# First stage of a two-layer decoder: one semaphore for each quarter of x, statistics taken quarter by quarter

### What does this kernel compute?

```python
def _layernorm(x, axis=-1, eps=1e-05):
    m = jnp.mean(x, axis=axis, keepdims=True)
    v = jnp.var(x, axis=axis, keepdims=True)
    return (x - m) / jnp.sqrt(v + eps)
...
x = x + _L0_attn_ref(_layernorm(x, axis=-1), ...)
x = x + _L0_xattn_ref(_layernorm(x, axis=-1), ctx_1024, ...)
x = x + _L0_ffn_ref(_layernorm(x, axis=-1), ...)
x = x + _L1_attn_ref(_layernorm(x, axis=-1), ...)
x = x + _L1_xattn_ref(_layernorm(x, axis=-1), ctx_1024, ...)
x = x + _L1_ffn_ref(_layernorm(x, axis=-1), ...)
```

### Which lines change?

Each quarter of x counts up a semaphore of its own. VectorE waits for one quarter at a time and takes the statistics and the aggregation of its 8 tiles. GpSimd waits for the 8 aggregations of a quarter, and copies, adds and takes the power for its 8 columns. The transfers, their order and the end of the stage stay as they are.

```diff
-        x_loaded = Tally(nc, "ld_x_loaded", 0)
+        PARTS = 4
+        n = B // PARTS
+        x_loaded = [Tally(nc, f"ld_x_loaded{q}", 0) for q in range(PARTS)]
...
-            for q in range(4):
-                n = B // 4
+            for q in range(PARTS):
                 sp.dma_start(st.x[:, q * n * D:(q + 1) * n * D].rearrange("p (n d) -> p n d", n=n),
-                             io["x"].rearrange("(n p) d -> p n d", p=P)[:, q * n:(q + 1) * n, :]).then_inc(x_loaded.sem, 16)
+                             io["x"].rearrange("(n p) d -> p n d", p=P)[:, q * n:(q + 1) * n, :]).then_inc(x_loaded[q].sem, 16)
...
         def _(dve):
-
-            dve.wait_ge(x_loaded.sem, 64)
-            for b in range(B):
-                dve.bn_stats(raw[:, b, :], st.x[:, b * D:(b + 1) * D]).then_inc(stats_ready.sem, 1)
-            dve.wait_ge(stats_ready.sem, B)
-            for b in range(B):
-                dve.bn_aggr(mv[:, b, :], raw[:, b, :]).then_inc(aggr_ready.sem, 1)
+            for q in range(PARTS):
+                dve.wait_ge(x_loaded[q].sem, 16)
+                for b in range(q * n, (q + 1) * n):
+                    dve.bn_stats(raw[:, b, :], st.x[:, b * D:(b + 1) * D]).then_inc(stats_ready.sem, 1)
+                dve.wait_ge(stats_ready.sem, (q + 1) * n)
+                for b in range(q * n, (q + 1) * n):
+                    dve.bn_aggr(mv[:, b, :], raw[:, b, :]).then_inc(aggr_ready.sem, 1)
...
             pool.memset(mhalf[:, :], -0.5).then_inc(half_ready.sem, 1)
-            pool.wait_ge(aggr_ready.sem, B)
-            pool.tensor_copy(st.mean[0][:, :], mv[:, :, 0])
-            pool.tensor_scalar(var[:, :], mv[:, :, 1], EPS, None, ALU.add).then_inc(var_ready.sem, 1)
-            pool.wait_ge(var_ready.sem, 1)
-            pool.wait_ge(half_ready.sem, 1)
-            pool.tensor_tensor(st.rstd[0][:, :], var[:, :], mhalf[:, :], ALU.pow).then_inc(var_ready.sem, 1)
+            for q in range(PARTS):
+                part = slice(q * n, (q + 1) * n)
+                pool.wait_ge(aggr_ready.sem, (q + 1) * n)
+                pool.tensor_copy(st.mean[0][:, part], mv[:, part, 0])
+                pool.tensor_scalar(var[:, part], mv[:, part, 1], EPS, None, ALU.add).then_inc(var_ready.sem, 1)
+                pool.wait_ge(var_ready.sem, 2 * q + 1)
+                pool.wait_ge(half_ready.sem, 1)
+                pool.tensor_tensor(st.rstd[0][:, part], var[:, part], mhalf[:, part], ALU.pow).then_inc(var_ready.sem, 1)
```

### What did one profiled run look like?

One profiled execution on the slowest core, in us unless ns is written; L12 is line 12 of the kernel. 1 busy time (PEld: TensorE's weight loads), 2 busy tenths in 40 slices (PEclk: granted clock), 3 DMA queues, 4 the chain that ended last, 5 costly groups with the idle time before them and its releaser, 6 DMA issues. The chain is left out here.

```text
span 3300.5 us, 48907 instructions
## 1 busy us (share of the span) xinstructions
PE 2701.9 (82%) x15158; PEld 1851.4 (56%) x15167; DVE 1633.5 (49%) x3642; ACT 1022.8 (31%) x2340; POOL 901.2 (27%) x943
## 2 busy tenths in 40 slices
PE   3999999889897456898888888878989870299998
PEld 1555555667676233566666656546767660166665
DVE  3666566445455888444555544543445434122222
ACT  0222222335353344232332222214545420022222
POOL 2433444222221233222322211122121203422222
PEclk9999999899998778788887779988999965599999
DMA  3000000100000000100000000000000064222222
GB/s 95 1 0 0 0 0 0 54 14 7 14 7 17 0 0 0 34 0 0 0 0 0 0 13 0 0 10 11 6 13 8 5 184 174 74 46 45 45 46 35
DMA packets 69207, 79.29 MB, mean 24 GB/s; under 512 B 7456, under 2 KB 64032, under 8 KB 69152
## 3 DMA queue, kind: packets, MB, share of 16 engines
q1 hardware_dynamic: 49088, 54.27, 5.4%
q0 software_dynamic: 13296, 17.77, 3.3%
q10 hardware_dynamic: 6768, 6.56, 0.6%
HBM read 47.11 MB, written 31.46 MB: 24 GB/s over the span
## 5 line engine op out<-in xcount | busy, mean ns | idle before, releaser
L501 POOL TENSOR_TENSOR self_kbd<-self_kT,weights_even 128x1280 f32<-128x1280 f32 x64 | 184.1, 2894 | 114.1 <-ACT self_kT L745 95.5
L2152 POOL DMA_INDIRECT out<-tile_result,tile_home x71 | 110.5, 1557 | 324.8 <-DVE tile_result L2254 319.8
L1310 POOL TENSOR_TENSOR perf_f<-perf_f,perf_floor 128x512 f32<-128x512 f32 x128 | 132.9, 1038 | 225.0 <-ACT perf_f L1482 225.0
L773 ACT ACTIVATE mask_sc<-mask_wide_bank,mask_mx 128x128 f32<-128x128 f32 x512 | 146.9, 385 | 120.5 <-DVE mask_mx L894 120.5
L773 ACT ACTIVATE cross_sc<-cross_wide_bank,cross_mx 128x128 f32<-128x128 f32 x512 | 146.8, 384 | 85.8 <-DVE cross_mx L894 85.7
L1374 PE MATMUL perf_wide_bank<-weights_odd,perf_qk 128*128 128x512 f32 x256 | 165.7, 748 | 3.0 <-DVE perf_f L1543 2.3
L2229 DVE TENSOR_TENSOR tile_y<-tile_silu,tile_up_bank 128x512 f32<-128x512 f32 x71 | 48.9, 688 | 229.3 <-PE tile_up_bank L2177 229.3
L1482 ACT ACTIVATE perf_f<-perf_f 128x512 f32<-128x512 f32 x128 | 80.6, 630 | 234.3 <-DVE perf_f L1543 234.3
L2177 PE MATMUL tile_gate_bank<-moe_w,tile_xT 128*128 x284 | 135.0, 598 | 0.3 <-issue 0.3
L1539 DVE TENSOR_REDUCE perf_mx<-perf_wide_bank 128x8 f32<-128x512 f32 x128 | 87.9, 686 | 94.1 <-PE perf_wide_bank L1374 92.5
L2193 PE MATMUL tile_res_bank<-moe_w,tile_yT 128*128 x568 | 134.2, 380 | 0.0
(11 more groups left out here) (347 smaller groups left out, 6207.1 us busy)
## 6 DMA issues: line engine op xcount, KB each, us to landing
slot_x<-moe_unused SPq DMA_DIRECT2D x1, 9159.0 KB, 45.0
tile_rows<-slot_x SPq DMA_DIRECT2D x71, 129.0 KB, 2.0
moe_w<-in_moe_w SPq DMA_DIRECT2D x8, 1024.0 KB, 14.2
stream<-in_x SPq DMA_DIRECT2D x4, 1024.0 KB, 14.8
mask_cin<-in_ctx SPq DMA_DIRECT2D x8, 512.0 KB, 3.9
cross_cin<-in_ctx SPq DMA_DIRECT2D x8, 512.0 KB, 3.8
out<-stream ACTq DMA_DIRECT2D x1, 4096.0 KB, 21.4
moe_w<-in_moe_w SPq DMA_DIRECT2D x8, 512.0 KB, 12.3
```

Of the source, the lines that this page charges most:

```text
L501: pool.tensor_tensor(kbd[:, j % KB, :, :], bc(kT[:, c, t, :][:, None, :], [P, KH, KC]), table, ALU.mult).then_inc(ready.sem, 1)
L773: ex = act.activation(sc[:, s % 4, h, :], wide.bank(s)[:, h * S:(h + 1) * S], ACT.Exp, bias=mx[:, s % 4, h:h + 1])
L1310: pool.tensor_tensor(flat, flat, bc(floor[:, :], [P, HH * NF]), ALU.add).then_inc(f_ready.sem, 1)
L2152: pool.indirect_dma_start(out, bass.IndirectOffsetOnAxis(home[:, t.slot:t.slot + 1], 0), res[:, t.slot, :], None, compute_op=ALU.add).then ...
```

### What were the times without the change?

| what | value |
|---|---|
| median of 3 runs | 3298.64 us (3294.32 to 3308.37) |
| the profiled execution's own time | 3302.73 us |
| its span in the trace | 3300.5 us |
| PE (matmul) busy | 2701.9 us, 82% of the span |
| VectorE (DVE) busy | 1633.5 us, 49% |
| GpSimd (POOL) busy | 901.2 us, 27% |
| DMA, of 16 engines, 0 to 44.1 us / mean over the span | 153 / 24 GB/s |

### What was expected?

Bound, where the change acts, by a 21.88 us chain on one engine after another, TensorE idle; 8.48 us would stay, saving 13.4, less some 0.2 for waits: 3298.6 - 13.2 = 3285.4 us, range 3276 to 3296.

### Did it help?

New time over old: 0.9953, so close to no change.

The changed kernel takes 3278.22 us (median of 21 runs, 3264.99 to 3288.25), the kernel before in the same comparison 3294.32 us (21 runs, 3278.10 to 3308.37). The ratio is 0.9953 with a 95% interval of 0.9937 to 0.9969: 0.47% faster, or 15.5 us of 3294.32 with an interval of 10.2 to 20.8. The profiled execution took 3280.98 us (span 3278.8 us); that of before took 3302.73 us.

What follows compares the result with a forecast made beforehand.

Steps and rivals of the forecast that it cites:

- What stays behind the last landing: First stage, last landing of x to first normalisation: 8.48 us left of 21.88, a saving of 13.4, some 0.2 to extra waits.
- The power over 8 columns: GpSimd, first stage: a power over 8 columns estimated at 1.67 us, from 1.04 for 4 columns and 5.47 for 32.
- Quarters that land further apart than VectorE needs for one: First stage: x's transfers land on average several microseconds apart, more than a quarter's VectorE work of about 3.2 us.
- One for one to the end: Behind the first stage: later stages only start earlier, so 3298.6 us falls by 13.2 to 3285.4.
- The way to end slower: Matmul between 80 and 400 us: clock 0.90 instead of 0.95 adds 16.7 us, giving 3302; slower by over 0.5%: 0.05.
- the predicted 13.2: Whole kernel: time saved in us, from 13.4 saved in the first stage less some 0.2 for extra waits.
- the half per cent that was forecast only just: Whole kernel: -0.40%, just short of half a per cent; within 0.5%: 0.71, faster by over 0.5%: 0.24.

### Why was the prediction right?

The changed kernel is faster because three quarters of the first norm's statistics and of its powers, which stood behind the last landing of x, now run while x is still arriving; only the end of the third quarter's work, its power above all (23.61 to 25.28 us), falls behind the last landing, and there it runs beside VectorE's work on the last quarter. The first normalisation starts at 31.41 us instead of 44.75, and this lead of 13.34 us reaches the end of the kernel, as far as the scatter lets one see. With five of the six sublayers left out, the two kernels differed by 13.05 us in the runs at a clock of 0.96 and by 13.38 in those at 0.95. With the earlier start cancelled by 13.3 us of extra powers behind the changed first stage, whose results nothing reads, the time was 3288.47 us against 3288.67 of the kernel before.

The steps of the prediction, one by one:

- **What stays behind the last landing.** The prediction summed 8.48 us, with 0.2 us for new waits: a quarter of the statistics and aggregation (3.20), hand-over, copy and add (0.74 at most), a power over 8 columns (1.67), and 2.87 us from the end of the power to the first normalisation. Measured: 3.35 us of VectorE (22.98 to 26.33), 0.55 us to the start of the power (26.88), 1.67 us of power (to 28.55), 2.86 us to the first normalisation (31.41). That is 8.43 us from the start of the last quarter's statistics, and about 8.9 from the last landing.
- **The power over 8 columns.** It was estimated at 1.67 us from 1.04 us for 4 columns and 5.47 for 32, and measured at 1.67.
- **Quarters that land further apart than VectorE needs for one.** The prediction took this from an average of several microseconds against 3.2 us of work, and it failed for the last pair. The starts released by a landing were 7.45, 12.67 and 19.68 us, gaps of 5.2 and 7.0, but the last transfer landed at about 22.5, only 2.8 us on, and VectorE needs 3.3 us from one quarter to the next. So quarter 4 began at 22.98 and not at 22.5. It failed in the same way in all four traces in which VectorE takes the quarters as they land: each time it came to quarter 4 straight from quarter 3. The miss cost half a microsecond in this execution, and it is hidden in the 13.34 us because x itself landed about 0.4 us earlier than in the trace of before (22.87); that the two nearly cancel is luck.
- **One for one to the end.** The prediction let the later stages only start earlier. Right: with ten extra powers behind the first stage of the kernel before, the first normalisation started 55.41 us later and the kernel took 55.2 us longer (49.7 to 61.2, over 4 runs).
- **The two halves of the change.** With only the statistics in quarters the first normalisation came 8.24 us earlier and the kernel gained 8.2 us (4.6 to 12.2). With the whole change it came another 5.10 us earlier (36.51 to 31.41); 3.80 of them are the power, 5.47 us for 32 columns against 1.67 for 8, 1.1 is the earlier turn to quarter 4 in that execution, and 0.2 the shorter copy and add over 8 columns.
- **The way to end slower.** A lower granted clock in the first attention did not come: its matmuls ran at a mean clock of 0.95 in both traces, and it took 561.7 against 561.8 us.

The measured difference of the medians, 16.1 us, is 2.9 us above the predicted 13.2, and the profiled pair differ by 21.7 us. I take this surplus for scatter; it is not shown to be that. The interval of the full comparison, 10.2 to 20.8 us, holds 13.3. The kernel before alone had medians of 3294.32, 3288.67 and 3291.43 us in three comparisons (21, 29 and 8 runs), which lie further apart than the surplus. The 21 runs of the changed kernel range from 3264.99 us at a mean clock of 0.889 to 3288.25 at 0.882, with a mean clock of 0.8848; that of the kernel before was 0.8841 over its 29 runs and 0.8859 over its 8, so a higher clock with the change is not to be seen. In single traces the performer stage, the attention part of the fourth sublayer, which the change does not touch, took 587.6, 583.9, 595.6 and 584.0 us with all or part of the change, and 595.4 and 589.1 without it. What is not shown is that the later stages of the full kernel gain exactly nothing: with the start put back by the extra powers, the interval leaves room for 8.2 us faster to 3.3 us slower, and at equal clock for 2.3 faster to 0.8 slower.

The predicted time itself, 3285.4 us, is 7.2 us above the measured 3278.22. Of these, 4.3 come from its starting point, 3298.64 us as the median of three runs, where 21 runs gave 3294.32; the other 2.9 are the surplus. And the gain of 0.47% fell within the half per cent that was forecast only just: its interval is 0.31 to 0.63%.

The granted clock of a stretch is a mean of two levels, 1.2 and 2.4 GHz, and it differed between executions of the same stage: the performer stage's was 0.80 to 0.83 over the same 2304 matmuls, which were busy for 526.12 us in one trace and 512.38 in another. So one pair of traces that differ in a stage that the change does not touch does not by itself tell what the change did. The page "TensorE: Matmul & The Clock Gate" of the Trainium skill, Part 1 on the clock gate, says that the number of matmuls at the low level at the start of a kernel is run-variable for one and the same kernel; the traces here show such a variation, but in stages far behind the start.

The change gives each quarter a semaphore of its own. The page "DMA: Bandwidth & Descriptors" of the Trainium skill says, in "Why a DMA increments its semaphore by 16 and not by 1", that a partial count on a semaphore which several transfers in flight share can be reached before the first of them has fully landed. No run here shows that; it bears on whether the data are there when they are read, and not on the time.

### What carries over to other kernels?

Where a stage loads everything, then reduces everything, and the next stage waits for it, read the timeline from the last landing to the next stage's first instruction: only the part of that chain that belongs to the last piece has to stay there, and its length can be summed from rows before anything is built. Look at the arrival of each piece and not at their mean: the last piece can come sooner after the one before it than an engine needs for a piece. For a gain smaller than the scatter of the whole kernel, compare stage by stage, or cut both kernels behind the stage in question and compare at equal clock.

### What did the runs show of the hardware that I had not expected?

- GpSimd's power grows evenly by columns: 1.036 us for 4, 1.67 for 8, 5.47 for 32, that is 0.158 us a column over 0.40 us. By this estimate cutting it into quarters costs 0.40 us three more times, and here these fall before the last quarter's turn.
- The four equal transfers of x do not land evenly: 5.2, 7.0 and 2.8 us apart in the trace after (in the three other traces that show it the third came 7.0 to 8.1 us behind the second), with the weights of the first attention arriving from another queue in the same stretch. That these weights are the reason was not tested.
- The kernel before with five of its six sublayers left out showed two times, 612.6 and 617.6 us (means), for the same program on the same chip, at mean clocks of 0.960 and about 0.948; in the full kernel the first attention took 555.9 us at 0.97 in one trace, and 561.1 to 561.8 at 0.95 in the other five.
